# Later rows ahead of the expert choice, the int8 weight scale spread over two groups, and first expert weights split earlier

## The diff under test

- The maximum over the int8 weights moves from i = 1 to i = 0; its transposes, the scale, the reciprocal and the quantising move to other places in i = 1, with another bank and other tiles.
- In the last groups the rstd of the last rows goes ahead of a scatter on POOL, the last rows are normalised into a tile of their own (`c_full`), their logits are made in halves, and the exponential of the group before goes behind two copies.
- The first parts of the expert weights are laid out elsewhere and split in another order.
- `wo_low(1)`, `wq_low(1)` and one residual go behind row maxima or other work.

```diff
@@ -124,6 +124,7 @@
         rscale = sb("rscale", [P, D], fp32)
+        bv_sb = sb("bv_sb", [P, D], fp32)
         zrow = sb("zrow", [P, ROW], fp32)
@@ -146,7 +147,6 @@
         w_stage = xs1[:, :, :].rearrange("p a b -> p (a b)")[:, 0:KC * D].rearrange("p (k n) -> p k n", k=KC)
-        bv_sb = rscale
         bo_sb = zrow[:, 0:D]
@@ -173,7 +173,7 @@
-            return probs if s == LAST - 1 else xn
+            return c_full if s == LAST else probs if s == LAST - 1 else xn
@@ -192,10 +192,11 @@
         w2_hi, w2_lo = mb("w2_hi", [P, 2, UC, D], f32r), mb("w2_lo", [P, 2, UC, D], f32r)
-        tT_hi, tT_lo = mb("tT_hi", [P, KC, CAP], f32r), mb("tT_lo", [P, KC, CAP], f32r)
+        w1_hi = mb("w1_hi", [P, 2, KC, UF], f32r)
         hid = mb("hid", [P, 2, UC, CAP], fp32)
         h_hi, h_lo = mb("h_hi", [P, 2, UC, CAP], f32r), mb("h_lo", [P, 2, UC, CAP], f32r)
-        w1_hi, w1_lo = mb("w1_hi", [P, 2, KC, UF], f32r), mb("w1_lo", [P, 2, KC, UF], f32r)
+        w1_lo = mb("w1_lo", [P, 2, KC, UF], f32r)
+        tT_hi, tT_lo = mb("tT_hi", [P, KC, CAP], f32r), mb("tT_lo", [P, KC, CAP], f32r)
         tok = mb("tok", [P, RT, ROW], fp32)
@@ -396,6 +397,8 @@
                 wait(sp, o_done, NSUB * s)
+                if s == 0:
+                    sp.wait_ge(rhs_T, 1)
                 for g in range(HPC):
@@ -657,8 +660,8 @@
             bias_xb(LAST, 3)
+            tail_root(LAST, 0)
             scatter_rows(LAST - 2)
-            tail_root(LAST, 0)
             tail_root(LAST, 1)
@@ -750,6 +753,8 @@
                     act.wait_ge(sum_done, KC * NS)
+                elif s == LAST:
+                    act.wait_ge(o_done, NSUB * LAST)
                 else:
@@ -782,12 +787,15 @@
-            def logits_bias(s):
-                act.wait_ge(r_log, s - NSUP + 1)
+            def logits_bias(s, tiles=(0, NSUB)):
+                second = tiles[0] > 0
+                act.wait_ge(r_log, s - NSUP + 1 + second)
                 wait(act, r_lt, s - NSUP)
...
                     act.wait_ge(st_done, HPC * KC * NSUP)
-                a.activation(logP, log_bank(s)[:, :], ACT.Identity, bias=bsw_sb[:, 0:1]).then_inc(r_log_evac, 1)
+                part = slice(P * tiles[0], P * tiles[1])
+                a.activation(logP[:, part], log_bank(s)[:, part], ACT.Identity,
+                             bias=bsw_sb[:, 0:1]).then_inc(r_log_evac, 1)
@@ -932,16 +940,17 @@
             logits_bias(LAST - 1)
-            choice_exp(LAST - 1)
             tail_norm(LAST, 0)
...
             route_copy(LAST, 1)
+            choice_exp(LAST - 1)
             tail_norm(LAST, 2)
             tail_norm(LAST, 3)
+            logits_bias(LAST, (0, 2))
             route_copy(LAST, 2)
             route_copy(LAST, 3)
-            logits_bias(LAST)
+            logits_bias(LAST, (2, 4))
             choice_exp(LAST)
@@ -975,14 +984,11 @@
             act.wait_ge(o_done, NSUB * NS)
+            w1_high(0, 0)
             w2_high(0, 0)
-            act.wait_ge(r_plain, NSUB * NSUP)
-            act.wait_ge(slot_store[0], SLOTS_ALL // 2)
-            act.wait_ge(slot_store[1], SLOTS_ALL // 2 - SLOTS_HEAD)
-            act.wait_ge(slot_head, SLOTS_HEAD)
-            w1_high(0, 0)
+            w1_high(0, 1)
             rows_high(0)
-            w1_high(0, 1)
+            act.wait_ge(plain_end, LATE_ALL)
             hidden(0, 0)
@@ -1075,22 +1081,22 @@
                 dve.wait_ge(ld_w["rhs"], 16)
-                dve.wait_ge(k_done, 2 * KC)
-                v.tensor_reduce(xn[:, 0, :], w_stage.rearrange("p k n -> p n k"), AX.X, ALU.max,
+                v.tensor_reduce(c_full[:, 0, :], w_stage.rearrange("p k n -> p n k"), AX.X, ALU.max,
                                 apply_absolute_value=True).then_inc(rhs_amax, 1)
...
                 dve.wait_ge(rhs_T, 1)
-                v.tensor_reduce(amax[:, :], o_bank[:, :].rearrange("p (c k) -> p c k", c=KC), AX.X,
+                v.tensor_reduce(amax[:, :], sum_bank[:, :].rearrange("p (c k) -> p c k", c=KC), AX.X,
                                 ALU.max).then_inc(rhs_col, 1)
...
                 dve.wait_ge(rhs_row, 1)
-                step(v.tensor_scalar(rscale[:, :], o_bank[:, :], 1e-12, float(np.float32(1) / np.float32(127)),
+                step(v.tensor_scalar(rscale[:, :], sum_bank[:, :], 1e-12, float(np.float32(1) / np.float32(127)),
                                      ALU.max, ALU.mult))
...
             def rhs_inverse():
+                dve.wait_ge(k_done, 2 * KC)
                 step(v.reciprocal(xn[:, 1, :], rscale[:, :]))
@@ -1251,7 +1257,7 @@
                 n = s - NSUP
-                dve.wait_ge(r_lt, n + 1)
+                dve.wait_ge(r_lt, n + 1 if s < LAST else n + 2)
                 v.tensor_copy(logits[:, :, :], log_bank(s)[:, 0:NSUB * E].rearrange("p (j e) -> p j e", e=E))\
@@ -1326,6 +1332,8 @@
                         inverse(O, 1)
+                    if i == 1:
+                        rhs_columns()
                     if tt:
@@ -1344,26 +1352,26 @@
                     if i == 1:
+                        rhs_scale()
                         v_copy(1, 1)
-                        rhs_maxima()
+                        rhs_inverse()
                     if oo:
...
                             c_scale(O, m)
-                    if i == NSUP + 1:
-                        wo_low(1)
                     if i == 0:
...
                         row_max(F, 0)
-                    if i == 1:
-                        rhs_columns()
                     if fr:
                         q_low(F, 1)
+                    if i == NSUP + 1:
+                        wo_low(1)
                     if oo:
...
                     if i == 1:
-                        rhs_scale()
+                        rhs_quantise(0)
+                        rhs_quantise(1)
                     if int8_tail:
@@ -1392,8 +1400,6 @@
                         place_tokens(TT)
-                    if i == 1:
-                        rhs_inverse()
                     if oo:
@@ -1401,18 +1407,20 @@
                     if i == 1:
-                        for k in range(KC):
-                            rhs_quantise(k)
+                        rhs_quantise(2)
+                        rhs_quantise(3)
+                    if i == 0:
+                        rhs_maxima()
                     if fr:
                         q_low(F, 3)
+                        row_max(F, 2)
                     if i == 0:
                         k_low(1, 3)
-                    if fr:
-                        row_max(F, 2)
+                    if oo:
+                        residual(O, 1)
                     if i == NSUP - 2:
...
                     if oo:
-                        residual(O, 1)
                         tail_stat(O, 0)
@@ -1462,10 +1470,12 @@
             tail_stat(LAST, 0)
-            for j in range(NSUB):
-                plain(LAST - 2, j)
+            plain(LAST - 2, 0)
+            plain(LAST - 2, 1)
             residual(LAST, 2)
             tail_shift(LAST, 0)
+            plain(LAST - 2, 2)
+            plain(LAST - 2, 3)
             residual(LAST, 3)
@@ -1525,17 +1535,17 @@
+            dve.wait_ge(slot_store[0], SLOTS_ALL // 2)
+            dve.wait_ge(slot_store[1], SLOTS_ALL // 2 - SLOTS_HEAD)
+            dve.wait_ge(r_plain, NSUB * NSUP)
+            w1_low(0, 0)
+            rows_norm(0)
+            dve.wait_ge(plain_store, PLAIN_ALL)
+            rows_low(0)
+            w1_low(0, 1)
             dve.wait_ge(plain_late, LATE_ALL)
             w2_low(0, 0)
-            dve.wait_ge(slot_store[0], SLOTS_ALL // 2)
-            dve.wait_ge(slot_store[1], SLOTS_ALL // 2 - SLOTS_HEAD)
-            dve.wait_ge(slot_head, SLOTS_HEAD)
-            rows_norm(0)
-            w1_low(0, 0)
-            rows_low(0)
-            dve.wait_ge(plain_store, PLAIN_ALL)
             dve.wait_ge(plain_end, LATE_ALL)
-            w1_low(0, 1)
             hidden_low(0, 0)
@@ -1696,6 +1706,8 @@
                     wait(pe, inv_done, 2 * s)
+                    if s == 1:
+                        pe.wait_ge(rhs_evac, 1)
                     if 0 <= s - 2 < NSUP:
@@ -1714,7 +1726,7 @@
                     if s == 0:
-                        pe.wait_ge(rhs_evac, 1)
+                        pe.wait_ge(v_evac, 2 * B)
                     if 0 <= s - 1 < NSUP:
@@ -1781,23 +1793,23 @@
-            def route_logits(s):
+            def route_logits(s, tiles=range(NSUB)):
                 n = s - NSUP
                 pe.wait_ge(consts_ready, 7)
-                pe.wait_ge(rt_evac, NSUB * (n + 1))
+                pe.wait_ge(rt_evac, NSUB * n + tiles[-1] + 1)
                 if s >= LAST - 1:
...
                     pe.wait_ge(r_place, n - 1)
-                for j in range(NSUB):
+                for j in tiles:
                     for k in range(KC):
...
-            def logits_back(s):
+            def logits_back(s, tiles=range(NSUB)):
                 n = s - NSUP
-                wait_apart(pe, r_log_evac, n + 1)
```

(25 more changed lines are left out.)

## The program it belongs to

```python
    x = x + _L0_xattn_ref(_layernorm(x, axis=-1), ctx_1024, itok_BxS_0_511, L0_xattn_Wq, L0_xattn_Wkv, L0_xattn_Wo)
    x = x + _L0_ffn_ref(_layernorm(x, axis=-1), L0_ffn_rhs)
    x = x + _L1_xattn_ref(_layernorm(x, axis=-1), ctx_1024, ctx_1024, L1_xattn_in_proj_weight, L1_xattn_in_proj_bias, L1_xattn_out_w, L1_xattn_out_b)
    x = x + _L1_ffn_ref(_layernorm(x, axis=-1), L1_ffn_w_switch, L1_ffn_b_switch, L1_ffn_w1, L1_ffn_b1, L1_ffn_w2, L1_ffn_b2)
    return x
# in _L0_ffn_ref (lhs are the normalised tokens, rhs the weights):
        lhs_scale = _absmax_scale(lhs, (2,))
        rhs_scale = _absmax_scale(rhs, (0,))
        q_rhs = jnp.clip(jnp.round(rhs / rhs_scale), -INT8_MAX, INT8_MAX).astype(jnp.int8)
        return acc.astype(jnp.float32) * lhs_scale * rhs_scale
# in _L1_ffn_ref:
        logits = x @ w_switch + b_switch
        probs = jax.nn.softmax(logits, axis=-1)
        pmax = probs.max(axis=-1)
        routes = probs.argmax(axis=-1)
        oh = (routes[:, None] == jnp.arange(E)[None, :]).astype(jnp.int32)
        pos = (jnp.cumsum(oh, axis=0) * oh).sum(-1) - 1
        keep = pos < capacity
        slot = jnp.where(keep, routes * capacity + pos, E * capacity)
        buf = jnp.zeros((E * capacity + 1, D), x.dtype).at[slot].set(x)
        h = jax.nn.relu(jnp.einsum('ecd,edh->ech', buf_e, w1) + b1[:, None, :])
        y = jnp.einsum('ech,ehd->ecd', h, w2) + b2[:, None, :]
        out = jnp.where(keep[:, None], y_flat[slot], x)
```

## Where the time went without the edit

| | us |
|---|---|
| median of three runs | 1250.49 (1249.64 to 1250.61) |
| profiled execution | 1251.68 |
| its span | 1249.9 |
| TensorE (PE) busy | 1158.4 (93%) |
| VectorE (DVE) busy | 899.2 (72%) |
| ScalarE (ACT) busy | 676.6 (54%) |
| GpSimd (POOL) busy | 288.5 (23%) |

### Profiler output for the unedited kernel

One profiled execution on the slowest core, in us unless ns is written; L12 is line 12 of the kernel. 1 busy time (PEld: TensorE's weight loads), 2 busy tenths in 40 slices (PEclk: granted clock), 3 DMA queues, 4 the chain that ended last, 5 costly groups with the idle time before them and its releaser, 6 DMA issues.

```text
span 1249.9 us, 23439 instructions
## 1 busy us (share of the span) xinstructions
PE 1158.4 (93%) x8864; PEld 855.4 (68%) x8864; DVE 899.2 (72%) x1548; ACT 676.6 (54%) x1037; POOL 288.5 (23%) x315
## 2 busy tenths in 40 slices
PE   6889899999999999899999999883999999999996
PEld 5655656656566566566667666463999999999995
DVE  6546987787788878888988978586555565665662
ACT  3353376575675665746645654533566465565561
POOL 7330324423411211412232232142010210110110
PEclk9798899999999999999999999995999999999998
DMA  9113043342441431333352342455646746845810
GB/s 314 43 35 111 18 128 91 133 156 80 123 145 43 154 86 68 111 92 102 89 164 82 86 114 70 136 205 183 240 138 241 281 153 221 309 157 190 311 39 18
DMA packets 84637, 170.59 MB, mean 136 GB/s; under 512 B 9139, under 2 KB 9779, under 8 KB 82624
## 3 DMA queue, kind: packets, MB, share of 16 engines
q1 hardware_dynamic: 80704, 161.15, 39.4%
q0 software_dynamic: 3840, 8.18, 1.8%
HBM read 139.63 MB, written 34.14 MB: 139 GB/s over the span
## 4 chain that ended last, share of the span: by engine, by line
PE 57%; DVE 25%; issue 6%; ACT 5%; DMA 4%; POOL 2%; SPq 1%; DVEq 0%; POOLq 0%; ACTq 0%
PE bank L301 14%; PE bank L302 13%; PE bank L303 13%; DVE negm L1108 9%; PE bank L1679 3%; DVE inv L1168 2%; PE bank L1757 2%; DMA c_full<-inv_scratch 2%; DVE cT_lo L1187 2%; PE bank L1705 2%; PE bank L1709 1%; DVE xs L1203 1%; PE bank L1575 1%; ACT probs L698 1%; PE bank L1587 1%
## 5 line engine op out<-in xcount | busy, mean ns | idle before, releaser
L698 ACT ACTIVATE probs<-bank 128x512 f32<-128x512 f32 x256 | 131.8, 603 | 75.1 <-PE bank L1686 75.1
L1108 DVE TENSOR_REDUCE negm<-bank 128x4 f32<-128x512 f32 x256 | 158.6, 683 | 11.6 <-PE bank L1642 9.8
L301 PE MATMUL bank<-tT_hi,w_hi 128*128 128x256 f32 x512 | 145.8, 285 | 2.0 <-DVE tT_lo L1499 2.0
L302 PE MATMUL bank<-tT_lo,w_hi 128*128 128x256 f32 x512 | 145.8, 285 | 0.0
L303 PE MATMUL bank<-tT_hi,w_lo 128*128 128x256 f32 x512 | 145.8, 285 | 0.0
L1493 DVE TENSOR_TENSOR w_lo<-w_raw,w_hi 128x2048 fp32r<-128x2048 f32 x32 | 73.3, 2290 | 71.6 <-ACT w_hi L955 71.6
L669 POOL DMA_INDIRECT out<-y_sb,tok_id x16 | 32.2, 2014 | 350.1 <-DVE y_sb L1525 347.7
L301 PE MATMUL bank<-xT_hi,wq_hi 128*128 128x512 f32 x256 | 108.2, 422 | 3.1 <-DVE qT_lo L1155 1.4
L955 ACT ACTIVATE w_hi<-w_raw 128x2048 fp32r<-128x2048 f32 x32 | 61.2, 1912 | 84.3 <-PE bank L303 84.3
L301 PE MATMUL bank<-wo_hi,cT_hi 128*128 128x512 f32 x240 | 102.0, 425 | 1.6 <-DVE xs L1203 1.5
L301 PEld LDWEIGHTS bank<-tT_hi,w_hi 128*128 128x128 f32 x512 | 99.2, 194 | 3.5 <-issue 2.4
(11 more groups left out here) (250 smaller groups left out, 2629.0 us busy)
## 6 DMA issues: line engine op xcount, KB each, us to landing
w_raw<-in_w SPq DMA_DIRECT2D x64, 1024.0 KB, 11.1
c_full<-inv_scratch SPq DMA_DIRECT2D x60, 256.0 KB, 4.5
xa<-in_x SPq DMA_DIRECT2D x32, 256.0 KB, 5.7
xb<-in_x SPq DMA_DIRECT2D x32, 256.0 KB, 2.8
x_scratch<-xs SPq DMA_DIRECT2D x32, 256.0 KB, 2.9
xa<-x_scratch SPq DMA_DIRECT2D x32, 256.0 KB, 5.0
xb<-x_scratch SPq DMA_DIRECT2D x32, 256.0 KB, 2.9
out<-xn SPq DMA_DIRECT2D x28, 256.0 KB, 3.8
```

The lines of the kernel that those rows point to most:

```text
L301: nc.tensor.matmul(out, a_hi, b_hi, start=start, stop=False)
L302: nc.tensor.matmul(out, a_hi, b_lo, start=False, stop=False)
L698: a.activation(probs[:, g, :], st_bank[g][:, :], ACT.Exp).then_inc(exp_done, 1)
L1108: v.tensor_reduce(negm[:, :, g, m], r_bank(m, g)[:, :].rearrange("p (j k) -> p j k", j=NSUB), AX.X, ALU.max, negate=True).then_inc(max_don ...
```

## Measured

Change in run time: -0.83%.

The kernel after the change takes 1237.91 us (median of 6 runs, 1236.1 to 1243.9) against 1248.52 us for the kernel before, run again beside it (6 runs, 1246.32 to 1250.61). The ratio is 0.9917, with a 95% interval of 0.9898 to 0.9937: it is faster by 10.4 us (7.9 to 12.7). The forecast was 1240.5 us, from a start of 1250.5 us: 10 us faster. The profiled execution took 1237.12 us, its span is 1235.4 us.

The account below looks back on a forecast made before the run. TensorE, busy 93% of the span, was taken as the bound, so only its waits could give time back. 1250.5 - 5 (int8 scale) - 4 (transition) - 1 (group 9) = 1240.5 us, range 1236.0 to 1246.0 us.

Parts of the forecast that it names:

- The int8 scale in group 1: Second group: weight maximum moves into VectorE idle time, reciprocal into its place, shortening the stretch before TensorE's 4.6 us wait; 5 us.
- 4.5 us less work for VectorE ahead of the wait: Second group: the busy stretch ending in TensorE's wait loses about the reciprocal and two small steps, some 4.5 us.
- some clock: Second group: the low clock of that stretch is in part avoided; no size of its own, counted within the 5 us.
- TensorE's price: Second group: TensorE waits about 0.7 us for the inverse before the new transposes.
- Group 9: Group 9: the split moved behind the maxima may give 1 us more.
- The transition: Serial chain between layer 1 and the experts: last rows, logits and weight split wait less; together 4 us.
- halves of the logits and their bias: Before the experts: half of the transposes, logits and transposes back run under other work, 1.9 us, plus about 0.3 us bias.
- an earlier third normalisation: Between layer 1 and the experts: the third normalisation starts sooner, some 1.5 us.
- the earlier weight split: Before the experts: the 2.20 us split leaves the chain, but cold transposes and copies take nearly as long; 0.3 us.
- The way to the other side: New early waits hold TensorE in groups 1 and 2, later weight splits hold the last rows: 1253.5 us; slower, chance 0.03.

## Afterwards

### Why the prediction was right, and where its sum was wrong

The whole change gained 10.4 us (7.9 to 12.7, by the ratio 0.9917); 10 us were forecast. The forecast time was 1240.5 us and the measured one 1237.9 us; 2.0 us of the difference are the kernel before, which took 1250.5 us first and 1248.5 us when run again. The main cause is that short instructions which waited for another engine, or long ones whose result was not yet wanted, stood in an in-order list ahead of work that TensorE was waiting for. Moving them took away three holds: in group 0 a wait of TensorE of 2.76 us became one of 1.21 us, in group 1 one of 4.6 us went, each with the low clock that followed it, and the serial stretch ahead of the experts lost 4.5 us. With one hold removed at a time the kernel was 3.1, 4.0 and 5.1 us faster; the sum, 12.2 us, lies within the interval of the whole change. Of the 14.5 us between the two profiled executions 12.1 us are TensorE's busy time, the same products at a higher clock, and the rest is waiting.

- **The int8 scale in group 1: 5 us forecast, 4.0 us measured alone (2.1 to 5.7 by the interval), 4.4 us by the trace.** The forecast was 4.5 us less work for VectorE ahead of the wait, 0.7 us back for a new wait, and some clock. The mechanism was as described: the 3.9 us maximum over the weights went into idle time, the 3.35 us reciprocal took its place, and the 4.6 us wait vanished. TensorE's price, a new wait for the inverse, was 0.8 us against 0.7 forecast; that its waits for the maxima ahead of the scores would grow too (4.0 to 6.2 us from 40 to 260 us) was not forecast. That the higher clock of TensorE added nothing fits VectorE as the limit of group 1, with about 4.5 us less to do there; this was not tested further.
- **Group 0: missing from the sum.** The forecast weighed one split that goes behind row maxima, in group 9, and did not see that the change also turns round `kT_lo` (the low part of the layer-1 keys) and the row maxima in group 0; the list of the change left it out as well. With this order changed alone the kernel gained 3.1 us (1.6 to 4.6), and 3.2 to 4.2 us by the traces. What the forecast missed is in the reading of the waits: their row said 7.4 us in 2 waits, the longest 4.6 us, and only the 4.6 us was asked about. The other 2.76 us had the same releaser, and its cause stood in the timeline: a 0.48 us instruction that had waited 1.08 us for ScalarE, directly ahead of the maxima.
- **Group 9: 1 us forecast for the split moved behind the maxima (`wo_lo`), and by the traces perhaps 2 us lost.** From the inverse of group 8 to that of group 9 it takes 50.43 us before and 50.21 us after, but these two are not alike: ahead of the split VectorE waited 1.89 us for the loaded inverses before and 0.84 us after. Two executions with the split in its old place and a wait as short as that (0.79 and 0.81 us) took 48.2 us. The wait of TensorE for the maxima did go, 3.08 us before and 0.26 us after, but behind the moved split now stand the low parts of c and the int8 results, and TensorE waits for these:

```profile
504.97 2.50 DVE L1187 TENSOR_TENSOR c_full<-c_raw,c_full 128x512 f32<-128x512 f32 x4 [0.84 <-DMA c_full<-inv_scratch]
...
510.88 2.97 DVE L1065 TENSOR_TENSOR wo_lo<-xs,wo_hi 128x2048 fp32r<-128x2048 f32 x1
513.77 2.35 DVE L1193 TENSOR_TENSOR cT_lo<-c_full,cT_hi 128x512 fp32r<-128x512 f32 x2
516.05 1.39 DVE L1243 SCALAR_TENSOR_TENSOR xn<-bank,lscale,rscale 128x512 f32<-128x512 f32 x2
```

  These are rows of VectorE's timeline after; TensorE's row there is

```profile
516.93 0.77 PE L302 MATMUL bank<-xT_hi,wq_hi 128*128 128x512 f32 x1 [3.44 <-DVE xn L1243]
```

  With the old order and the loads as early, the wait of TensorE for the maxima was 1.95 and 2.00 us and the granted clock behind it 1.00; here it is 3.44 us, and the clock falls to 0.57. The wait was moved, and against those two it grew. That 12.2 us of single gains became 10.4 us together would fit a loss of 2 us here, but it lies within the noise. All this is read from single executions; no run put that split back alone, so the loss is not shown.
- **The transition: 4 us forecast, 5.1 us measured alone (3.5 to 6.7), and 4.5 + 0.5 us by the trace.** The forecast sum was halves of the logits and their bias (2.2 us), an earlier third normalisation (1.5 us) and the earlier weight split (0.3 us). Three parts of the change were put back one at a time, all else of the changed transition kept. Logits in one piece cost 2.6 us of the stretch, so this term was a little small. The exponential put back ahead of the last rows cost 3.5 us: ScalarE stood idle 5.3 us in front of a 0.23 us instruction. The scatters put back ahead of the rstd of the last rows cost 1.3 us. All three had been named. Part of this gain is the clock too: before, TensorE waited 3.34 us for the last rows and their first eight transposes took 1.79 us; after, they followed without a wait and took 1.03 us. The earlier weight split gave 0.5 us, 0.3 forecast: the chain lost its 2.20 us split, but the transposes of the tokens (1.98 us, at a granted clock of 0.50) and their copies came up right behind it.
- **The way to the other side**, a slower kernel at 1253.5 us, was more waits from the new early semaphores. The one for the inverse in group 1 was real and cost 0.8 us; group 1 was 4.4 us shorter all the same. The stretch from the first expert product to the end is the same, 378.75 and 378.86 us, so the traces show nothing that the later splits held up.
- **The total was right partly by luck.** One term was missing (group 0, 3 to 4 us), one had perhaps the wrong sign (group 9, 1 us forecast, nothing or a loss found), the int8 term was up to 1 us too large and the transition 1 us too small.

On the clock: TensorE waited 2.76 us at 90.99 us, and its granted clock was 1.00 (2.4 GHz) up to 93.75 us, 0.54 in the 3.3 us after it and 0.65 in the next 5.4 us, that is for the most part its lower level of 1.2 GHz. The eight products there took 5.59 us and, where the wait was 1.21 us, 3.70 us at a granted clock of 1.00. Six executions with the wait of 2.76 us gave 4.89 to 5.63 us for them, two with 1.21 us gave 3.70 us. The Trainium skill, in TensorE: Matmul & The Clock Gate, section "HAM oscillation — how this bites in real kernels", describes a pattern like it in a thin matmul: TensorE waits for a transfer between bursts, the next burst starts at the low clock, and the loop is to be rearranged so that the engine keeps its high clock. By that the price of a wait is more than the wait, and the traces agree, though the wait here is for VectorE and shorter than those of the page's example: the order of two instructions in group 0 took 1.55 us off the wait and brought 4.1 us in all.

### What to carry to other kernels

In a row of waits, look at every wait of the total and not only at the longest, and for each ask what stands directly ahead of its releaser in that engine's list: a half-microsecond instruction that itself waits for a third engine can be the cause. Put instructions whose inputs come late behind those whose inputs are ready and whose result the busiest engine wants; and before moving a long one later, see what then stands behind it, or the wait only changes its name. Before two stretches are compared, see whether the transfers ahead of them landed alike. A wait of the tensor engine in a dense stretch is to be priced with the products at the low clock that may follow.

### What was not expected of the hardware

The middle of the kernel takes 646.6 to 655.6 us (from the inverse of group 1 to that of group 15) in the eight profiled executions of these kernels, although the code there is the same in most of them. Up to 3 us of it lie in one place, between the inverses of groups 8 and 9. With the code of before, seven executions, this stretch takes 47.9 to 48.6 us (four of them) or 50.4 to 50.8 us (three) and nothing between; the kernel after, with its other order there, takes 50.2 us. In the long ones the granted clock drops right after a wait of TensorE of 3.1 to 3.2 us, here in the kernel before, behind the wait that ends at 523.36 us:

```profile
523.40:527.00 3.60, 3.60 (x22) 1.56 (x23) 2.46 (x4) 2.06 (x4) 1.01 (x1) 0.60 0.38 146
```

The kernel after shows the same around its wait of 3.44 us, which ends at 516.93 us:

```profile
513.50:516.90 3.40, 0.00 (x0) 0.00 (x0) 3.40 (x5) 1.23 (x3) 1.51 (x2) 0.94 0.20 77
516.90:520.40 3.50, 3.47 (x9) 2.84 (x10) 3.50 (x4) 0.00 (x0) 2.94 (x2) 0.57 0.21 76
```

In the short ones the wait was 1.7 to 2.4 us long and the clock stayed at 1.00, as with the transition changed alone:

```profile
522.21 0.51 PE L1685 MATMUL bank<-qT_hi,kT_hi 32*128 32x512 f32 x4 [1.95 <-DVE negm L1112]
```

Ahead of it VectorE waited for the loaded inverses, 1.89 to 2.09 us in the three long executions and 0.49 to 1.24 us in the four short ones, so when a transfer lands seems to decide which kind it is; that was not tested. Other places vary too: the first inverse of group 0 starts at 102.2 to 106.1 us in the six executions with the old order there, and from group 14 to 15 it takes 29.6 us in three of the eight and 31.1 to 31.2 us in the others. It makes two profiled executions a poor measure of a change of 10 us here (14.5 us apart), while some stretches between fixed instructions repeat: the way from the inverse of group 15 to the last choice was 39.87, 40.21 and 40.14 us in the three kernels that leave it as it was, and 35.35 and 35.25 us in the two that have it changed in full.
